# Graph layer: relation weights split into two fp32r halves, message read-outs and early loads moved

## The chip, the cores and the metric

The kernel runs on one core of a Trainium2 chip. A core has TensorE (PE; its weight loads are shown as PEld), VectorE (DVE), ScalarE (ACT), GpSimd (POOL) and SyncE (SP), which run side by side and wait for each other by semaphores. The metric is the device time of one execution in microseconds (us). The kernel before takes 724.4 us, the median of 3 runs (724.38 to 724.44).

## The reference

x has 50,000 nodes of 256 features, in fp32; 12,500 edges, sorted by destination, have a source, a destination and one of 8 types. A relational graph layer is computed on normed rows and added to x:

```
h   = relu(layernorm(x))
seg = dst * 8 + edge_type
mean[n, r] = mean of h[src] over the edges with destination n and type r (0 without edges)
out = x + relu(sum over r of mean[n, r] @ W[r]  +  h @ W_root  +  bias)
```

W is 8 x 256 x 256, W_root 256 x 256. Only a node that is some edge's destination has a message term; all nodes have the root term.

## The kernel before, in words

Nodes go through in 98 steps of 512 (four tiles of 128 rows, in two pairs). A step's pair of tiles is a "job". Every job goes the same way: statistics (bn, L613, VectorE), their square root (deviations, L518, ScalarE), reciprocal and scaled mean (scales, L621 and L623, VectorE), the norm with relu into h (norm, L530, two ScalarE instructions), four transposes into PSUM (turn, L1003, TensorE), a copy out of PSUM (evacuate, L538, ScalarE), the matmuls (product, L1014 to L1047, TensorE), and a read-out of psO (finish, L848, VectorE). There are two buffers of h, of psT and of hT, and four of psO.

Precision: a "split" job evacuates into hT_a, rounded to fp32r, and VectorE subtracts to get the rest, hT_b (split, L841). With the weights in two parts as well (wr_a and wr_b for W_root), three terms are multiplied: hT_a by wr_a, hT_a by wr_b, hT_b by wr_a, four matmuls of 128 x 256 each. A job that isn't split multiplies hT by fp32 weights; an fp32 matmul is two passes in the trace. The bias comes by a bf16 matmul (L1031), or, in a "seeded" job, by a ScalarE copy of bias_two into psO ahead of the product (seed, L551).

Stages, with the steps in each:

- PRE (4) and SORT (10): VectorE ranks the edges by type (first_tasks); GpSimd (lanes, L440) and VectorE (tiles1, L704) make one-hot tiles, and TensorE multiplies them (permute, L987), which gives gidx, the list of sources sorted by type. LINK (6): the gathers of messages begin.
- MSG (18): each step has five jobs in the order EDEDE. An E job is a pair of edge tiles, gathered into gs by GpSimd's indirect DMAs (L446). Its product is h of the sources times W[r], where r is one type per tile: types_of (L1007) loads six packed types into a register of TensorE, and the matmul's weight address is worked out from it. E jobs are not split: 8 fp32 passes from w_sb. VectorE copies psO back to gs (L857), and SyncE writes six tiles of messages to DRAM (L395). At the end of steps 0 to 13 of this stage VectorE does one of msg_tasks (L829), index work on the destinations.
- BRIDGE (4), AGG (25, order EDED): messages are gathered back by destination (L460) and joined into the root products of the destination rows in orow by a selection matrix (join, L1049). ROOT (31): dense jobs only.

The order on each engine is written out by hand. VectorE in a message step, for each job: split of the next job, after the first job scales, finish of this job, then statistics for the step after next, and after the last job the task. ScalarE, for each job: evacuate, seed of the next job, norm of the job after next; deviations after the first. TensorE: transposes of the next job, then the product of this one. SyncE issues the first loads in one list (L358 to L376), then for each step the store of x, the messages and the next load. SBUF that only the early work uses (pre) lies under orow; free_after_sort (L251) says how many of orow's 100 blocks can be gathered before it is free, here 46.

## Time and profile before

| | |
|---|---|
| median of 3 runs | 724.4 us |
| profiled execution, its own time | 725.88 us |
| its span, first to last instruction | 724.1 us |
| PE, PEld, DVE, ACT, POOL busy | 680.3, 640.3, 641.2, 591.4, 453.8 us |
| mean granted TensorE clock | 0.988 |
| HBM read, written | 101.34 MB, 78.56 MB |

All times below are of the one profiled execution; the span leaves out what lies ahead of the first and behind the last instruction. An instruction's duration reaches to its end, and the next one on the same engine often starts before that, so rates are read from starts. The idle time in brackets is the engine's, and what follows the arrow is what ended it.

### The profile page before, as it was taken

The numbers are of one execution on the slowest core, as the hardware profiler recorded it, in microseconds if no ns is written. First come the engines' busy times: TensorE is split into PE (matmuls) and PEld (weight loads), VectorE is DVE, ScalarE is ACT, GpSimd is POOL, SyncE is SP. The second block draws the span as 40 slices with busy tenths as digits, with TensorE's granted clock in tenths as the row PEclk, the third lists the DMA queues.
The fourth block names the chain that finished last, engine by engine and source line by source line (L and its number), as shares of the span: only waits on it lengthen the run. The fifth ranks groups of instructions, "written<-read, shape, count | busy, mean of one in ns | idle before, by whom it ended". The sixth has DMA issues, their size and how long they took to land.

```text
span 724.1 us, 15868 instructions
## 1 busy us (share of the span) xinstructions
PE 680.3 (94%) x5021; PEld 640.3 (88%) x5021; DVE 641.2 (89%) x1381; ACT 591.4 (82%) x1257; POOL 453.8 (63%) x519
## 2 busy tenths in 40 slices
PE   4899998899999999998999999999999999999990
PEld 3789998799898889997899999999999999999990
DVE  6999999788989998769999999999999889999980
ACT  4566688788887878888888898888888889999970
POOL 2099927545877777746777777777677776522221
PEclk9999999999999999999999999999999999999996
DMA  6854559778778778978777787777776779999741
GB/s 188 302 208 169 175 202 330 251 225 282 261 258 274 249 255 246 331 261 304 269 233 247 229 247 245 235 250 251 238 230 216 244 237 340 336 308 303 256 172 51
DMA packets 68902, 179.38 MB, mean 248 GB/s; under 512 B 10493, under 2 KB 27544, under 8 KB 68822
## 3 DMA queue, kind: packets, MB, share of 16 engines
q1 hardware_dynamic: 48870, 125.79, 51.6%
q0 software_dynamic: 19536, 51.79, 22.7%
q8 instruction: 43, 0.70, 0.4%
q10 hardware_dynamic: 416, 0.79, 0.3%
q14 instruction: 37, 0.30, 0.1%
HBM read 101.34 MB, written 78.56 MB: 248 GB/s over the span
## 4 chain that ended last, share of the span: by engine, by line
PE 74%; DVE 19%; issue 2%; ACT 2%; DMA 1%; POOL 0%; SPq 0%; POOLq 0%; DVEq 0%
PE psO L1042 40%; PE psT L1003 15%; PE psO L1026 11%; PE psO L1055 6%; DVE raw L613 4%; DVE xr L853 3%; DVE tiles L704 3%; PE psO L1031 2%; DVE hT_b L845 2%; DMA xr<-in_x_dram 1%; ACT h L530 1%; PE psR L992 1%; DVE gs L857 1%; DVE back L766 1%; DVE rank L763 1%
## 5 line engine op out<-in xcount | busy, mean ns | idle before, releaser
L530 ACT ACTIVATE h<-xr,nmean,rstd 128x256 f32<-128x256 f32 x392 | 212.3, 590 | 31.6 <-DVE nmean L623 31.2
L1003 PE MATMUL psT<-ident,h 128*128 128x128 f32 x1200 | 182.2, 275 | 11.5 <-ACT h L530 11.1
L1042 PE MATMUL psO<-wr_a,hT_a 128*128 128x256 f32 x912 | 172.1, 310 | 0.0
L1003 PEld LDWEIGHTS psT<-ident,h 128*128 128x128 f32 x1200 | 145.3, 142 | 28.5 <-issue 10.4
L845 DVE TENSOR_TENSOR hT_b<-psT,hT_a 128x512 fp32r<-128x512 f32 x228 | 155.3, 681 | 16.3 <-ACT hT_a L538 15.5
L1042 PE MATMUL psO<-wr_a,hT_b 128*128 128x256 f32 x912 | 148.2, 285 | 10.7 <-DVE hT_b L845 10.5
L502 POOL DMA_INDIRECT out_dram<-orow,oidx x99 | 97.5, 984 | 92.1 <-issue 48.4
L446 POOL DMA_INDIRECT gs<-in_x_dram,gidx x108 | 110.1, 1020 | 61.2 <-issue 31.7
L853 DVE SCALAR_TENSOR_TENSOR xr<-psO,xr 128x512 f32<-128x512 f32 x196 | 133.7, 682 | 16.2 <-PE psO L1042 15.4
L1042 PE MATMUL psO<-wr_b,hT_a 128*128 128x256 f32 x912 | 145.5, 282 | 0.0
L538 ACT ACTIVATE hT_a<-psT 128x512 fp32r<-128x512 f32 x228 | 133.3, 585 | 11.4 <-PE psT L1003 9.4
L1042 PEld LDWEIGHTS psO<-wr_a,hT_b 128*128 128x128 f32 x912 | 124.7, 190 | 14.1 <-DVE hT_b L845 13.8
L613 DVE BATCH_NORM_STATS2 raw<-xr 128x6 f32<-128x512 f32 x196 | 130.0, 697 | 2.7 <-DMA xr<-in_x_dram 2.6
L1042 PEld LDWEIGHTS psO<-wr_a,hT_a 128*128 128x128 f32 x912 | 128.9, 189 | 3.6 <-ACT hT_a L538 0.2
L1042 PEld LDWEIGHTS psO<-wr_b,hT_a 128*128 128x128 f32 x912 | 124.1, 188 | 0.0
L460 POOL DMA_INDIRECT gs<-msgs,midx x100 | 94.8, 948 | 42.6 <-issue 40.7
L452 POOL DMA_INDIRECT orow<-in_x_dram,gidx x100 | 94.7, 947 | 30.5 <-issue 30.5
L1026 PE MATMUL psO<-w_sb,hT 128*128 x432 | 103.3, 382 | 0.0
L559 ACT ACTIVATE psO<-bias_two 128x512 f32<-128x512 f32 x157 | 93.3, 594 | 0.0
L1026 PEld LDWEIGHTS psO<-w_sb,hT 128*128 128x128 f32 x432 | 78.8, 192 | 8.7
L440 POOL TENSOR_SCALAR lanes<-iota_f,coll 128x128 f32<-128x128 f32 x90 | 53.0, 611 | 32.4 <-DVE coll L693 32.4
L530 ACT ACTIVATE h<-orow,nmean,rstd 128x256 f32<-128x256 f32 x100 | 54.4, 592 | 16.6 <-DVE nmean L629 16.6
(171 smaller groups left out, 709.4 us busy)
## 6 DMA issues: line engine op xcount, KB each, us to landing
out_dram<-xr SPq DMA_DIRECT2D x98, 512.0 KB, 3.4
xr<-in_x_dram SPq DMA_DIRECT2D x97, 512.0 KB, 5.9
msgs<-gs SPq DMA_DIRECT2D x18, 768.0 KB, 4.8
smat<-dsts SPq DMA_DIRECT2D x25, 256.0 KB, 5.7
w_sb<-in_L_gnn_W_dram SPq DMA_DIRECT2D x2, 1024.0 KB, 11.7
gs<-in_x_dram,gidx POOLq DMA_INDIRECT x108, 3.9
orow<-in_x_dram,gidx POOLq DMA_INDIRECT x100, 3.9
gs<-msgs,midx POOLq DMA_INDIRECT x100, 4.3
```

What stands on the lines that cost most here:

```text
L446: G.indirect_dma_start(out=gs[:, st.gx + k, :], out_offset=None, in_=x[:, :], in_offset=bass.IndirectOffsetOnAxis(ap=gidx[:, c:c + 1], axi ...
L452: G.indirect_dma_start(out=orow[:, place(b), :], out_offset=None, in_=x[:, :], in_offset=bass.IndirectOffsetOnAxis(ap=gidx[:, TILES + b:TI ...
L460: G.indirect_dma_start(out=gs[:, st.gm + k, :], out_offset=None, in_=msgs[:, :], in_offset=bass.IndirectOffsetOnAxis(ap=midx[:, c:c + 1], ...
L502: G.indirect_dma_start(out=out[:, :], out_offset=bass.IndirectOffsetOnAxis(ap=oidx[:, b:b + 1], axis=0), in_=orow[:, place(b), :], in_offs ...
L530: ins = A.activation(h[j.n % 2][:, c, :], rows1, ACT.Relu, scale=rstd[u][:, t:t + 1], bias=nmean[u][:, t:t + 1])
L538: A.activation(into[j.n % 2][:, :, :], psT[j.n % 2][:, :, :], ACT.Copy).then_inc(hT_ready, 1)
L613: ins = V.bn_stats(raw[st.s % 2][:, 2 * q:2 * q + 2, :].rearrange("p t c -> p (t c)"), rows2.rearrange("p t f -> p f t"))
L845: V.tensor_tensor(hT_b[j.n % 2][:, :, :], psT[j.n % 2][:, :, :], hT_a[j.n % 2][:, :, :].bitcast(F32), ALU.subtract).then_inc(hb_ready, 1)
L853: V.scalar_tensor_tensor(out=rows2, in0=psO[v][:, :, :], scalar=0.0, in1=rows2, op0=ALU.max, op1=ALU.add).then_inc(fin_d, 1)
L1003: ins = nc.tensor.transpose(psT[j.n % 2][:, t * KC + k, :], h[j.n % 2][:, t, k * P:(k + 1) * P], ident[:, :])
L1026: ins = MM(psO[v][:, t, :], hT[u][:, t * KC + k, :], w_sb[:, bass.ds(r * F + k * R * F, F)], start=(t == 0 and k == 0), stop=(t == 1 and k ...
L1042: ins = MM(psO[v][:, t, :], left[u][:, t * KC + k, :], right[:, k, :], start=False, stop=(not j.agg and i == len(terms) - 1 and t == 1 and ...
```

## The change

- W goes into two fp32r halves. It is loaded into w_sb, which now lies in gs (not yet in use then). ScalarE copies it in four parts of 1024 columns into w_a (rounded) during step 1; GpSimd subtracts each part to get w_b, ahead of its lanes. w_a and w_b are early memory under orow, so free_after_sort goes from 46 to 30.
- E jobs of the message stage are split jobs: VectorE's hT_b, and three terms of four fp32r matmuls.
- Of the three E jobs of a message step, ScalarE copies the first two out of psO (take_message), VectorE the third. Who waits for a read-out asks the right semaphore (read_out, edges_done).
- In the message stage only the second dense pair is seeded; the first has the bias matmul.
- In SyncE's list the loads of W come right after bias_two, ahead of x 4 to 8, and the destinations last. bias_agg, its two loads and the memset of its first row go.

```diff
+COPIED = (0, 1)
+WPARTS = 4
-SEEDED = {..., MSG: (0, 1), ...}
+SEEDED = {..., MSG: (1,), ...}
+        w_sb = gs[:, :, :].rearrange("p a b -> p (a b)")[:, 0:KC * R * F]
-        w_sb = pre("w_sb", [P, KC * R * F])
+        w_a = pre("w_a", [P, KC * R * F], F32R)
+        w_b = pre("w_b", [P, KC * R * F], F32R)
...
+        def read_out(eng, j):
+            if j.dense:
+                eng.wait_ge(fin_d, j.d + 1)
+            elif j.copied:
+                eng.wait_ge(fin_c, j.c + 1)
+            else:
+                eng.wait_ge(fin_e, j.e + 1)
+        def edges_done(eng, st):
+            if st.kind == MSG:
+                eng.wait_ge(fin_c, max(j.c for j in st.jobs if j.copied) + 1)
+            eng.wait_ge(fin_e, max(j.e for j in st.jobs if not j.dense and not j.copied) + 1)
...
-            for s in range(2, 5):
+            for s in range(2, 4):
                 load_x(s)
             for t in range(2):
                 sp.dma_start(bias_two[:, t, :], b1.broadcast_to([P, F])).then_inc(s_btwo, 16)
-                sp.dma_start(bias_agg[:, t, :], b1.broadcast_to([P, F])).then_inc(s_btwo, 16)
-            load_list(rowd_i, dst, P + 1, s_ldst)
-            for s in range(5, XRING):
-                load_x(s)
             for k in range(KC):
                 sp.dma_start(w_sb[...], W[:, k * P:(k + 1) * P, :]...).then_inc(s_w, 16)
+            for s in range(4, XRING):
+                load_x(s)
+            load_list(rowd_i, dst, P + 1, s_ldst)
...
+            for c in range(WPARTS):                      # GpSimd, ahead of the lanes
+                pool.wait_ge(s_rounded, c + 1)
+                G.tensor_tensor(w_b[:, part(c)], w_sb[:, part(c)], w_a[:, part(c)].bitcast(F32),
+                                ALU.subtract).then_inc(s_halved, 1)
...
+            def take_message(j):
+                if j and j.copied:
+                    act.wait_ge(prods, j.n + 1)
+                    A.activation(edge_x(j.step, j.pair), psO[j.n % PSLOTS][:, :, :], ACT.Copy).then_inc(fin_c, 1)
+            def round_weights(c):
+                act.wait_ge(s_w, 16 * KC)
+                A.activation(w_a[:, part(c)], w_sb[:, part(c)], ACT.Copy).then_inc(s_rounded, 1)
...
                     if pl.job(j.n + 2):
                         norm(pl.job(j.n + 2))
+                    take_message(pl.job(j.n - 1))
+                    if st.s == 1:
+                        for c in (2 * i, 2 * i + 1):
+                            round_weights(c)
...
             def finish(j):
+                if j.copied:
+                    return
...
-                    for t in range(2):
-                        r = types_now[2 * j.pair + t]
-                        for k in range(KC):
-                            ins = MM(psO[v][:, t, :], hT[u][:, t * KC + k, :], w_sb[:, bass.ds(r * F + k * R * F, F)], ...)
+                    for i, (left, right) in enumerate(((hT_a, w_a), (hT_a, w_b), (hT_b, w_a))):
+                        if i == 2:
+                            pe.wait_ge(hb_ready, j.k + 1)
+                        for t in range(2):
+                            r = types_now[2 * j.pair + t]
+                            for k in range(KC):
+                                ins = MM(psO[v][:, t, :], left[u][:, t * KC + k, :], right[:, bass.ds(r * F + k * R * F, F)], ...)
```

## Rows read from the trace of the kernel before

**Rows 1.** the page: busy time of each engine.

```profile
PE 680.3 (94%) x5021; PEld 640.3 (88%) x5021; DVE 641.2 (89%) x1381; ACT 591.4 (82%) x1257; POOL 453.8 (63%) x519
```

**Rows 2.** engines by stage: stretch, its length, busy us (x instructions), clock, DMA.

```profile
37.60:102.00 64.40, 63.18 (x483) 60.64 (x483) 62.84 (x182) 44.48 (x92) 52.18 (x89) 1.00 0.53 184
...
130.30:323.40 193.10, 189.02 (x1238) 173.15 (x1239) 162.73 (x296) 161.34 (x325) 132.99 (x133) 0.99 0.80 263
...
342.90:583.50 240.60, 239.75 (x1849) 227.72 (x1848) 220.54 (x494) 211.80 (x474) 180.81 (x189) 1.00 0.75 239
```

**Rows 3.** timeline of weight loads, message stage: start us, us, group [idle before].

```profile
201.29 0.54 PEld L1042 LDWEIGHTS psO<-wr_a,hT_a 128*128 128x128 f32 x4
...
202.74 0.46 PEld L1003 LDWEIGHTS psT<-ident,h 128*128 128x128 f32 x4
...
203.17 1.60 PEld L1026 LDWEIGHTS psO<-w_sb,hT 128*128 128x128 f32 x8
...
205.33 1.60 PEld L1026 LDWEIGHTS psO<-w_sb,hT 128*128 128x128 f32 x8
```

**Rows 4.** engines in one root step and one message step.

```profile
640.00:643.95 3.95, 3.95 (x36) 3.91 (x34) 3.92 (x9) 3.76 (x10) 0.98 (x1) 1.00 1.05 333
313.20:323.40 10.20, 10.20 (x70) 9.43 (x69) 6.90 (x12) 8.84 (x19) 4.19 (x5) 1.00 0.80 259
```

**Rows 5.** groups by line and shape: xcount, busy us, mean ns, idle before.

```profile
L845 DVE TENSOR_TENSOR hT_b<-psT,hT_a 128x512 fp32r<-128x512 f32 x228 | 155.3, 681 | 16.3 <-ACT hT_a L538 15.5 <-DVE rowe L738 0.2
...
L440 POOL TENSOR_SCALAR lanes<-iota_f,coll 128x128 f32<-128x128 f32 x90 | 53.0, 611 | 32.4 <-DVE coll L693 32.4
...
L857 DVE COPY gs<-psO 128x512 f32<-128x512 f32 x54 | 37.1, 687 | 11.6 <-PE psO L1026 11.4
...
L566 ACT ACTIVATE wr_a<-wr_sb 128x512 fp32r<-128x512 f32 x1 | 0.6, 613 | 0.0
...
L869 DVE MEMSET bias_agg<- 1x512 f32 x1 | 0.5, 485 | 0.2 <-DVE rowpad L684 0.2
```

**Rows 6.** timeline of the message stage, VectorE and GpSimd around one long task.

```profile
183.63 0.95 POOL L446 DMA_INDIRECT gs<-in_x_dram,gidx  x1 [0.30 <-issue]
...
184.51 2.28 DVE L763 TENSOR_TENSOR_SCAN rank<-notfirst,onehot 100x1024 f32<-100x1024 f32 x1
...
184.88 2.67 POOL L446 DMA_INDIRECT gs<-in_x_dram,gidx  x1 [0.30 <-issue]
...
186.83 0.69 DVE L845 TENSOR_TENSOR hT_b<-psT,hT_a 128x512 fp32r<-128x512 f32 x1
```

**Rows 7.** timeline, another long task and the wait behind it.

```profile
216.40 0.55 DVE L778 COPY link_row<-psP 8x400 f32<-8x400 f32 x1
...
219.52 0.65 DVE L845 TENSOR_TENSOR hT_b<-psT,hT_a 128x512 fp32r<-128x512 f32 x1
...
220.23 0.53 PEld L1042 LDWEIGHTS psO<-wr_a,hT_b 128*128 128x128 f32 x4 [1.13 <-DVE hT_b L845]
```

**Rows 8.** waits of the message stage: waiter, releaser, us in total, times, longest.

```profile
PEld psO L1042 <- DVE hT_b L845: 5.2, 7, 1.2
```

**Rows 9.** line 1026: sequencer instructions, ns min/median/max.

```profile
L1026 PEldq FUSED_REGOPS  x216: 46/46/46, 130.9 to 321.2; - x108
```

**Rows 10.** timeline of the first stage, ScalarE and VectorE.

```profile
20.27 1.09 ACT L530 ACTIVATE h<-xr,nmean,rstd 128x256 f32<-128x256 f32 x2 [2.56 <-DVE nmean L623]
...
23.73 0.30 ACT L518 ACTIVATE std<-raw,eps 128x4 f32<-128x4 f32 x1 [0.89 <-DVE raw L613]
...
24.20 1.22 DVE L672 TENSOR_TENSOR rank<-rank,total 100x1024 f32<-100x1024 f32 x1
...
26.71 0.18 DVE L621 RECIPROCAL rstd<-std 128x4 f32<-128x4 f32 x1
```

**Rows 11.** DMA rate in the first stage (last two columns).

```profile
13.80:20.00 6.20, 6.20 (x25) 4.78 (x24) 4.80 (x7) 1.69 (x4) 0.00 (x0) 1.00 0.69 86
...
25.20:32.00 6.80, 5.01 (x27) 3.84 (x25) 6.56 (x12) 2.87 (x7) 0.00 (x0) 1.00 1.09 372
```

More of the change, by code:

```diff
@@ L57, with __init__ @@
 class Job:
-    def __init__(self, n, step, pair, dense, number, k, split, b, seeded):
+    def __init__(self, n, step, pair, dense, number, k, split, b, seeded, copied):
         self.b, self.seeded = b, seeded
+        self.copied = not dense and step.kind == MSG and pair in COPIED
         self.n, self.step, self.pair, self.dense, self.split, self.k = n, step, pair, dense, split, k
         self.d = number if dense else None
-        self.e = None if dense else number
+        self.e = None if dense or self.copied else number - copied
+        self.c = copied
         self.agg = not dense and step.kind == AGG
@@ L100, in __init__ @@
         self.steps = [Step(self, s) for s in range(self.STEPS)]
-        self.jobs, dense, edges, split, seeds = [], 0, 0, 0, 0
+        self.jobs, dense, edges, split, seeds, copied = [], 0, 0, 0, 0, 0
         for st in self.steps:
@@ L107, in __init__ @@
                 count[is_dense] += 1
-                halves = pair in SPLIT[st.kind] if is_dense else st.kind == AGG
+                halves = not is_dense or pair in SPLIT[st.kind]
                 j = Job(len(self.jobs), st, pair, is_dense, dense if is_dense else edges, split, halves,
-                        seeds, pair in SEEDED[st.kind] if is_dense else st.kind == AGG and pair in SEEDED_EDGES)
+                        seeds, is_dense and pair in SEEDED[st.kind], copied)
+                copied += j.copied
                 dense, edges, split = dense + is_dense, edges + (not is_dense), split + halves
@@ L268, in build @@
         s_btwo = sem("s_btwo")
-        s_lane0 = sem("s_lane0")
+        s_rounded = sem("s_rounded")
+        s_halved = sem("s_halved")
         seeds = sem("seeds")
@@ L332, in lanes_on_dve, with part @@
             return c % 8 == 7
-        def last_edge(st):
-            return max(j.e for j in st.jobs if not j.dense) + 1
+        def read_out(eng, j):
[9 more added lines that the diff above has]
+            eng.wait_ge(fin_e, max(j.e for j in st.jobs if not j.dense and not j.copied) + 1)
+        def part(c):
+            wide = KC * R * F // WPARTS
+            return slice(c * wide, (c + 1) * wide)
         def edge_x(st, q):
@@ L484, in _ @@
             pool.wait_ge(s_weights, 1)
-            pool.wait_ge(fin_e, last_edge(pl.step(BRIDGE0 - 1)))
+            edges_done(pool, pl.step(BRIDGE0 - 1))
             pool.sem_inc(fetches, 1)
@@ L488, in _ @@
                 if s >= AGG0 + 1 and s - 1 + ASLOTS < ROOT0:
-                    pool.wait_ge(fin_e, last_edge(pl.step(s - 1)))
+                    edges_done(pool, pl.step(s - 1))
                     pool.sem_inc(fetches, 1)
@@ L497, in _ @@
                 if b % ATILES == 0:
-                    pool.wait_ge(fin_e, last_edge(pl.step(AGG0 + b // ATILES)))
+                    edges_done(pool, pl.step(AGG0 + b // ATILES))
                 steps_needed = G.value_load(need_i[0:1, 1, b:b + 1], min_val=1, max_val=STEPS)
@@ L1018, in product @@
                 if old:
-                    pe.wait_ge(fin_d if old.dense else fin_e, (old.d if old.dense else old.e) + 1)
+                    read_out(pe, old)
                 if j.seeded:
```

29 lines of the change are left out of this document (12 added, 17 removed).

## The prediction, made before the change was run

> **What bounds the kernel now.** I read the busy line of the page first: TensorE 680.3 us of 724.1, VectorE 641.2, ScalarE 591.4 [rows 1]. Three engines are close together, so an average decides nothing and the next view is the table by stage [rows 2]. The reader is to see that the bound changes hands: in the sort stage VectorE is busy for 62.84 of 64.40 us, in the message stage TensorE for 189.02 of 193.10, in the aggregation stage TensorE for 239.75 of 240.60. All that the change does to the matmuls lies in the message stage; its loads, roundings and subtractions lie in the first 37 us.
>
> Then the timeline of the weight loads gives TensorE's unit costs, as differences of starts [rows 3]. A dense pair's twelve fp32r matmuls run from 201.29 to 202.74, 1.45 us; the four transposes to 203.17, 0.43; a message pair's eight fp32 passes with the next transposes take 203.17 to 205.33, 2.16, thus 1.73 without them. A message step of three message and two dense pairs should take 3 x 2.16 + 2 x 1.88 = 10.24 us, and the stretch of an undisturbed one is 10.20 with TensorE busy throughout [rows 4]. That sum closing is the evidence that TensorE alone sets such a step. The root step shows the unseeded pair: 3.95 - 2 x 1.88 = 0.19 for the bias matmul [rows 4].
>
> Last, the waits of the message stage: TensorE's loads for the third term waited 5.2 us for VectorE's hT_b, in 7 waits [rows 8]. They stand behind the long index tasks that VectorE does at the end of a step.
>
> **The change part by part.**
>
> *Message products.* A message pair goes from 1.73 to a dense pair's 1.45 us, 0.28 less; pair 0 of the dense ones loses its seed and pays 0.19. Per step 3 x 0.28 - 0.19 = 0.65, over 18 steps 11.7 us gained, if nothing but TensorE sets the step (9.59 us).
>
> *Register arithmetic.* A message product has 12 matmuls with an offset from a register instead of 4. A fused register instruction takes 46 ns and there are now 216, 4 to a pair [rows 9]. Eight more are at most 0.37 us a pair, none at least, if offsets are kept from one term to the next. They run while earlier matmuls execute: cost 0. Without that cover it is 54 x 0.37 = 20 us, less what dense pairs give back.
>
> *ScalarE.* The undisturbed step has 19 instructions in 8.84 us [rows 4]. One seed goes, two copies come: 20, some 9.3 of 9.59. The root step runs at 3.76 of 3.95 (95%) without TensorE idling, so I take 0. A copy waits for a product; behind it in ScalarE's order stands the next evacuation, for which TensorE waits. Between the evacuation of the following pair and the copy stand two norms, 1.5 us of work at 8.84/19 each, about the length of the product: the wait is nearly nothing. Without this cover see the third rival.
>
> *VectorE.* Each message pair now needs the subtraction for hT_b (681 ns), and two of three lose their copy (687 ns) [rows 5]. From the root step, 3.92 us with six large instructions and about 0.3 of small ones, a large one takes 0.60 start to start. A step had 12 of them (two hT_b, five statistics, five read-outs), now 13: about 8.15 us of 9.59 against 7.55 of 10.24. Undisturbed steps keep TensorE as the bound. Steps with a long task do not. The task at 216.40 ends at 219.52, 3.12 us, and TensorE then waits 1.13 [rows 7]: 2.0 us are free. The one from 184.51 to 186.83 is 2.32 [rows 6]. Eight tasks of step length over 2 us, read in the same way, add up to 21.2 us; 21.2 - 8 x 1.95 = 5.6 agrees with the 5.2 of waits, so the free time is 1.95 per task. After the change VectorE does another hT_b ahead of the last copy, and the two statistics before it push it back: by the order of the code it reaches the task about 0.55 us later against the end of the product, and the third term that waits comes 0.1 earlier. The free time falls to 1.3: 21.2 - 8 x 1.3 = 10.8 us of stalls, 5.6 more than the 5.2 now. Bounds: 0 more (the free time stays) and 11 more (it falls to nearly nothing). I take 5.6, since the same sum reproduces the present waits. Message stage: 11.7 - 5.6 = **6.1 us gained**.
>
> *GpSimd's gathers.* Two gathers start 1.25 us apart [rows 6]; late message steps have 8, 10.0 us. Forecast steps there average above 10, so this hides, but it is a floor for anyone who expects more. The second copy of the weights takes 16 rows of orow's place, so 16 gathers move out of the end of the message stage into aggregation. There a step is 240.60/25 = 9.62 us [rows 2] against 8 gathers in 10.0: 0.4 behind per step over 18 steps instead of 14, 7 us at most, hidden by message gathers that run seven steps ahead. Cost 0.
>
> *Start: loads.* SyncE's queue now has two loads of x and two bias broadcasts ahead of the weights, and x 4 to 8 and the destinations behind. Data: until 13.8 us three x loads, then the four broadcasts crawl, 6.2 us at 86 GB/s, while the weights later flow at 372 [rows 11]. Without one x load (0.52 MB, 1.4 us at 372) and half the broadcasts: 13.8 - 1.4 + 3.1 = 15.5; 2.1 MB of weights take 5.6 us: 21.1, or 24.2 if two broadcasts take as long as four. I take 22.5, nearer the low end since the slowest of the DMA engines sets the landing. The x loads and stores behind them come some us later than now, the destinations are first read in the message stage: 0.
>
> *Start: ScalarE.* It is free for the roundings at 21.4 (20.27 + 1.09) [rows 10] and stands still until 22.5. A rounding of 1024 columns costs between the 0.61 us that 512 take [rows 5] and twice that; I take 1.0, nearer to twice. Two to 24.5, evacuation and two norms 1.5 to 26.0, two to 28.0, the deviations 0.3 (they take 0.30 at 23.73 now): 28.3. VectorE wants them for the reciprocal at 26.71 [rows 10]: **1.6 late**; bounds 0 (21.1, 0.61 each) and 4.2 (24.2, 1.23 each). VectorE is the bound from here through the sort stage, so it carries through. The memset that goes gives back **0.5** (485 ns) [rows 5].
>
> *Start: GpSimd.* A subtraction over 1024 columns on GpSimd isn't in the trace. Below: VectorE's 681 ns for 512, twice, 1.4. Above: the nearest GpSimd row, 53.0/90 = 0.59 for 128 columns, eight times, 4.7, though part of that is fixed per instruction. I take 2.5. Four of them from 23.5 end near 33.5, ahead of the first lanes, for which GpSimd now waits 32.4 us idle [rows 5], that is until about 36.8: hidden; at 4.7 it would be 5.5 late. Beside them VectorE works on rank (24.20, 1.22 us) [rows 10] and can be held by the shared path: a gather of 0.95 took 2.67 while a scan ran [rows 6], here the other way round. Between 0 and one full subtraction each (10); I take **1.0**, as most of VectorE's work there reads PSUM or one operand. Start in all: 1.6 - 0.5 + 1.0 = **2.1 us lost**.
>
> The Trainium skill (SBUF - State Buffer, Who interferes with whom) says that a VectorE instruction with two SBUF inputs and a GpSimd one that reads SBUF lock each other out for the whole instruction. The stretched gather agrees as far as it goes; by that rule alone the start would cost up to 10 us, the second rival. It also has a price (GPSIMD Engine Reference, Elementwise - side-by-side cycle accounting): 4497 ns for 2048 columns of a two-input add, an estimate of 2.2 for 1024, by which the sum would be the same within 0.3 us.
>
> **Sum.** The profiled execution took 725.88 us with a span of 724.1; the median is 724.4. 6.1 - 2.1 = 4.0 off the span is 720.1, off the median **720.4 us**.
>
> **The rivals.**
> 1. *The start hides and tasks stall as now or a little more.* For it: ScalarE idles 2.56 us before 20.27 [rows 10], and the lower bounds of all start terms are near 0. Against: VectorE has no slack there. With a hidden start 724.4 - 6.1 - 0.5 = 717.8; with unchanged stalls as well 724.4 - 11.7 - 0.5 = 712.2, which the gathers' 10.0 us a step lifts to about 715.
> 2. *Slower: GpSimd's subtractions hold VectorE.* One mechanism, in the first 37 us: each locks VectorE's rank work out for its length, four times 2.5, and ScalarE's 1.6 is inside it. Start cost 10 - 0.5 = 9.5, result 724.4 - 6.1 + 9.5 = 727.8; it turns slower where the start costs over 6.1. For it: the stretched gather. Against: much of VectorE's work there has one operand in PSUM, and in the sort stage both run side by side with VectorE at 62.84 busy of 64.40 [rows 2].
> 3. *ScalarE becomes the bound.* If each of the two copies waits 0.45 us for its product, the step is 9.3 + 0.9 = 10.2, as now, and stalls and start remain: 724.4 + 5.6 + 2.1, less what a stalled step covers, about 728. For it: 97% busy. Against: the root step's 95%.
> 4. *The change's third of the matmul time is not there*, as register instructions hold TensorE's queue: a gain of 0.28 against a price of up to 0.37 a pair, 54 x 0.09 + 18 x 0.19 = 8 lost, with stalls hidden in it and the start 734. Against: 46 ns each beside 120 ns a matmul.
>
> **How the numbers follow.** Forecast (718.5 to 723.5) 0.53, start hidden 0.18, start hidden and stalls unchanged 0.07, held VectorE 0.11, ScalarE 0.07, registers 0.04. About 0.2% (1.45 us) is what a measurement of this kernel tells from no change. Of the forecast 0.04 and of the second rival 0.04 lie within it. With 0.02 of the third: faster 0.49 + 0.25 = 0.74, same 0.10, slower 0.07 + 0.05 + 0.04 = 0.16. The range runs from the hidden start with few stalls, 715, to the near side of the second rival, 726; the forecast's own is 718.5 to 723.5.
>
> **What would show it.** Undisturbed message steps of 9.6 us with twelve fp32r matmuls in 1.45; TensorE's waits for hT_b near 11 us; the deviations for step 3 released by the weights, and the reciprocal now at 26.71 one to four us later; GpSimd's four subtractions ended before the first lanes. Wrong if undisturbed message steps stay above 10, if the waits for hT_b stay near 5, or if the sort stage starts within 0.5 us of now.

## The result, and the profile after

The kernel after takes 723.19 us in the median of 14 runs, the kernel before beside it 724.42: the ratio is 0.9979, with a 95% interval of 0.9969 to 0.9989. The forecast was a gain of 4.0 us; 1.2 came. The profiled execution of the kernel after took 723.6 us with a span of 721.8, which is 2.3 us under the span before; so some 1.1 us of the gain that the table below shows is not in the medians: the profiled execution of the kernel before ran 1.5 us over its median.

Where the time went is read from the stages. Each step ends with its last product on TensorE; the table gives the length of each stage from those ends in the two traces.

| stage | before | after | difference | forecast |
|---|---|---|---|---|
| first (steps 0 to 3) | 37.6 | 42.95 | +5.3 | +2.1 |
| sort | 64.4 | 64.3 | -0.2 | 0 |
| link | 28.3 | 28.5 | +0.3 | 0 |
| message | 193.1 | 185.2 | -7.9 | -6.1 |
| all behind | 400.7 | 400.9 | +0.2 | 0 |

So the message stage gave 1.8 us more than was forecast, and the first stage took two thirds of it back. The page of the kernel after (busy time, share of the span, instructions; it answers [rows 1]):

```profile
PE 669.0 (93%) x5255; PEld 642.0 (89%) x5255; DVE 654.3 (91%) x1398; ACT 603.8 (84%) x1279; POOL 463.6 (64%) x523
```

VectorE went from 641.2 to 654.3 us. By stage (busy time of each engine, granted clock, DMA share, GB/s; it answers [rows 2], and its last line is an undisturbed message step, which answers [rows 4]):

```profile
0.00:42.90 42.90, 25.64 (x115) 20.30 (x115) 35.11 (x67) 23.08 (x44) 15.82 (x28) 0.96 0.66 233
...
135.70:320.90 185.20, 176.82 (x1473) 174.11 (x1473) 170.36 (x313) 169.32 (x343) 116.83 (x117) 0.99 0.80 262
292.10:301.75 9.65, 9.65 (x84) 9.56 (x82) 8.49 (x16) 9.44 (x20) 4.98 (x6) 1.00 0.99 333
```

The undisturbed message step is 9.65 us with TensorE busy throughout and ScalarE at 9.44: the forecast said 9.59 and 9.3. In the message stage as a whole TensorE is no longer busy from end to end (176.82 of 185.20, where it was 189.02 of 193.10), which is the stalls that the forecast charged. The timeline of the weight loads (start, us, engine, line, operation, out<-in) gives the message pair itself, as [rows 3] did before:

```profile
204.93 0.54 PEld L1067 LDWEIGHTS psO<-w_a,hT_a 128*128 128x128 f32 x4
...
206.36 0.46 PEld L1041 LDWEIGHTS psT<-ident,h 128*128 128x128 f32 x4
206.79 0.59 PEld L1067 LDWEIGHTS psO<-w_a,hT_a 128*128 128x128 f32 x4
```

From 204.93 to 206.36 is 1.43 us for the twelve matmuls; then the transposes, 0.43. The waits of the message stage (in total, times, longest), and from the timeline one place of this wait, behind the task that [rows 7] showed with 1.13 us:

```profile
PEld psO L1084 <- DVE hT_b L887: 9.9, 8, 1.9
```

```profile
221.62 0.53 PEld L1084 LDWEIGHTS psO<-wr_a,hT_b 128*128 128x128 f32 x4 [1.86 <-DVE hT_b L887]
```

The wait went from 5.2 us [rows 8] to 9.9 (forecast: near 11), and at this place from 1.13 to 1.86.

Now the first stage, which answers [rows 10]: ScalarE, GpSimd and VectorE on the same clock.

```profile
22.63 2.00 ACT L597 ACTIVATE w_a<-gs 128x1024 fp32r<-128x1024 f32 x2 [1.49 <-DMA gs<-in_L_gnn_W_dram]
...
26.00 1.99 ACT L597 ACTIVATE w_a<-gs 128x1024 fp32r<-128x1024 f32 x2
27.89 0.29 ACT L548 ACTIVATE std<-raw,eps 128x4 f32<-128x4 f32 x1
...
23.77 11.26 POOL L462 TENSOR_TENSOR w_b<-gs,w_a 128x1024 fp32r<-128x1024 f32 x4 [19.42 <-ACT w_a L597]
...
23.96 3.23 DVE L714 TENSOR_TENSOR rank<-rank,total 100x1024 f32<-100x1024 f32 x1
27.23 3.27 DVE L715 TENSOR_TENSOR rank<-rank,onehot 100x1024 f32<-100x1024 f32 x1
30.53 0.18 DVE L663 RECIPROCAL rstd<-std 128x4 f32<-128x4 f32 x1
30.75 1.97 DVE L665 SCALAR_TENSOR_TENSOR nmean<-raw,rstd 128x4 f32<-128x4 f32 x1
...
33.24 1.95 DVE L718 TENSOR_REDUCE rowp<-rank 100x128 f32<-100x1024 f32 x1
```

The weights land at 22.6 (forecast 22.5) and the deviations stand at 28.18 (27.89 + 0.29; forecast 28.3). The rows to look at are VectorE's: the rank addition took 1.22 us before [rows 10] and takes 3.23 now, with no wait noted beside it. The multiplication behind it and the small nmean (1.97 us; 0.16 in the kernel before) are stretched in the same way, and all three lie inside GpSimd's 11.26 us of subtractions. The reciprocal and the reduction between and behind them are not stretched.

### The profile page after: what moved, and what is told of

Same layout as the page of the kernel before. It is cut to its first block, busy times and chain, and to the rows that moved or that the text cites. A ratio compares the mean times of both kernels' runs of the same rounds, so it can differ in the third digit from the quotient of the medians.

```text
span 721.8 us, 16666 instructions
## 1 busy us (share of the span) xinstructions
PE 669.0 (93%) x5255; PEld 642.0 (89%) x5255; DVE 654.3 (91%) x1398; ACT 603.8 (84%) x1279; POOL 463.6 (64%) x523
## 3 DMA queue, kind: packets, MB, share of 16 engines
q0 software_dynamic: 19536, 51.79, 23.5%
## 4 chain that ended last, share of the span: by engine, by line
PE 70%; DVE 22%; issue 3%; ACT 2%; DMA 1%; POOL 0%; SPq 0%; POOLq 0%; DVEq 0%; ACTq 0%
PE psO L1084 39%; PE psT L1041 14%; PE psO L1067 7%; DVE raw L655 6%; PE psO L1097 6%; DVE xr L897 4%; DVE tiles L746 3%; DVE hT_b L887 3%; PE psO L1073 3%; DMA xr<-in_x_dram 1%; ACT h L560 1%; DVE back L808 1%; DVE rank L805 1%; PE psR L1030 1%; ACT hT_a L568 1%
## 5 line engine op out<-in xcount | busy, mean ns | idle before, releaser
L887 DVE TENSOR_TENSOR hT_b<-psT,hT_a 128x512 fp32r<-128x512 f32 x282 | 192.1, 681 | 24.6 <-ACT hT_a L568 23.4
L568 ACT ACTIVATE hT_a<-psT 128x512 fp32r<-128x512 f32 x282 | 165.8, 588 | 21.3 <-PE psT L1041 18.3
L1084 PE MATMUL psO<-wr_a,hT_a 128*128 128x256 f32 x912 | 174.2, 313 | 0.0
L1041 PEld LDWEIGHTS psT<-ident,h 128*128 128x128 f32 x1200 | 143.6, 142 | 25.1 <-issue 10.2
L1084 PEld LDWEIGHTS psO<-wr_a,hT_a 128*128 128x128 f32 x912 | 130.5, 190 | 4.3 <-ACT hT_a L568 0.2
L588 ACT ACTIVATE psO<-bias_two 128x512 f32<-128x512 f32 x139 | 82.9, 596 | 0.0
L1097 PE MATMUL psO<-gs,smat 128*128 128x256 f32 x200 | 59.4, 378 | 0.9 <-DVE gs L926 0.9
L560 ACT ACTIVATE h<-gs,nmean,rstd 128x256 f32<-128x256 f32 x108 | 58.6, 593 | 0.2 <-DVE nmean L665 0.2
```

Of the source, the lines that this page charges most:

```text
L560: ins = A.activation(h[j.n % 2][:, c, :], rows1, ACT.Relu, scale=rstd[u][:, t:t + 1], bias=nmean[u][:, t:t + 1])
L568: A.activation(into[j.n % 2][:, :, :], psT[j.n % 2][:, :, :], ACT.Copy).then_inc(hT_ready, 1)
L887: V.tensor_tensor(hT_b[j.n % 2][:, :, :], psT[j.n % 2][:, :, :], hT_a[j.n % 2][:, :, :].bitcast(F32), ALU.subtract).then_inc(hb_ready, 1)
L1041: ins = nc.tensor.transpose(psT[j.n % 2][:, t * KC + k, :], h[j.n % 2][:, t, k * P:(k + 1) * P], ident[:, :])
L1084: ins = MM(psO[v][:, t, :], left[u][:, t * KC + k, :], right[:, k, :], start=False, stop=(not j.agg and i == len(terms) - 1 and t == 1 and ...
L1097: MM(psO[j.n % PSLOTS][:, c, :], smat[st.nth % 2][:, b % ATILES, :], gs[:, st.gm + b % ATILES, :], start=False, stop=True, skip_group_chec ...
```

## The experiments

Theory 1: GpSimd's subtractions, which read SBUF, hold VectorE's instructions that take two operands from SBUF, and this is the first stage's extra loss. Rival A: ScalarE's roundings are. For the message stage the theory is that VectorE's free time behind a long task sets the stalls.

All medians, ratios to the kernel before (interval of 95%), and the stage that the experiment is about:

| kernel | us | ratio | what to look at |
|---|---|---|---|
| GpSimd only writes | 719.5 | 0.9932 (0.9918 to 0.9945) | first stage 39.15 |
| GpSimd copies | 720.3 | 0.9942 (0.9929 to 0.9955) | first stage 39.4 |
| subtractions behind the lanes | 727.2 | 1.0045 (1.0030 to 1.0059) | first 38.85, sort 72.2 |
| roundings later too | 726.7 | 1.0027 (1.0014 to 1.0040) | first 36.9, sort 73.2 |
| 16 parts in the first stage | 721.9 | 0.9958 (0.9945 to 0.9971) | first stage 40.8 |
| three copies by ScalarE | 720.6 | 0.9946 (0.9933 to 0.9959) | message stage 181.9 |
| one copy by ScalarE | 726.4 | 1.0026 (1.0014 to 1.0037) | message stage 189.5 |
| link stage, 16 parts behind 6 gathers | 724.4 | 1.0003 (0.9989 to 1.0017) | link stage 34.9 |
| three copies, link, 8 parts behind 12 | 723.8 | 0.9994 (0.9983 to 1.0005) | link stage 37.4 |
| the same, 4 parts | 723.4 | 0.9991 (0.9982 to 1.0000) | link stage 36.8 |
| the same, 8 parts, two copies | 726.5 | 1.0042 (1.0028 to 1.0055) | link stage 37.4 |
| the same, 16 parts, three copies | 717.2 | 0.9910 (0.9885 to 0.9934) | link stage 33.2 |
| three copies, link, 8 parts behind 6 | 721.0 | 0.9950 (0.9936 to 0.9964) | link stage 35.3 |
| three copies, parts between gathers | 716.9 | 0.9895 (0.9879 to 0.9911) | link stage 31.5 |
| three copies, 16 parts in the first stage | 718.7 | 0.9910 (0.9895 to 0.9926) | both gains |

The first two leave out the second half of the relation weights: they tell what holds VectorE, and are no kernels to use. Each ratio's kernel before was run again beside it (medians of 724.1 to 724.2 us). The stages are read from one profiled execution each. The first stage of eight of these kernels that do the same work in it (neither roundings nor subtractions) ends anywhere from 35.9 to 37.6 us, so a single difference of less than about 1 us between first stages tells nothing by itself.

### GpSimd writes, but does not read

```diff
-                G.tensor_tensor(w_b[:, part(c)], w_sb[:, part(c)], w_a[:, part(c)].bitcast(F32),
-                                ALU.subtract).then_inc(s_halved, 1)
+                G.memset(w_b[:, part(c)].bitcast(F32), 0.0).then_inc(s_halved, 1)
```

> The kernel after with each of GpSimd's four subtractions of the first stage replaced by a memset of the same 128x1024 part of w_b, behind the same wait (left out: the second half of the relation weights is zero). Theory 1 (the subtractions read SBUF and hold VectorE's two-input instructions): the two rank instructions are back at about 1.22 us each and the scale instruction behind them at 0.16, the first stage ends some 4 us earlier than in the kernel after (38.5 to 39.5 instead of 42.9), about 719 us. Rival A (the stage is late because ScalarE's roundings of W delay its deviations): those are unchanged, so the stage still ends near 42.9, 723 us. Rival B (any GpSimd work at that place holds VectorE, also one that only writes): 721 to 723.

719.5 us. The same stretch of the timeline, GpSimd and VectorE:

```profile
23.63 1.90 POOL L462 MEMSET w_b<- 128x1024 f32 x2 [19.27 <-ACT w_a L596]
...
23.50 1.21 DVE L713 TENSOR_TENSOR rank<-rank,total 100x1024 f32<-100x1024 f32 x1
24.75 1.23 DVE L714 TENSOR_TENSOR rank<-rank,onehot 100x1024 f32<-100x1024 f32 x1
28.16 0.18 DVE L662 RECIPROCAL rstd<-std 128x4 f32<-128x4 f32 x1 [2.19 <-ACT std L547]
28.37 0.16 DVE L664 SCALAR_TENSOR_TENSOR nmean<-raw,rstd 128x4 f32<-128x4 f32 x1
```

The first memset starts beside the rank addition and does not stretch it. Rival A alone would have left the stage at 42.9; it ends at 39.15. The memsets are GpSimd work in the same place, so work that only writes does not hold VectorE either (rival B). Nor is it the granted clock: over the first stage it is 0.96 in both, where it is 1.00 in the kernel before. A second thing is to be seen in the third VectorE row: without the hold, VectorE now stands idle for 2.19 us until ScalarE's late deviations come. So of the 5.86 us that the three instructions were stretched by in the kernel after (2.01 + 2.04 + 1.81), some two lay over a wait that was there anyway, and 42.95 - 39.15 = 3.8 is what the hold costs.

### GpSimd reads one operand

```diff
+                G.tensor_copy(w_b[:, part(c)], w_sb[:, part(c)]).then_inc(s_halved, 1)
```

> The kernel after with each of GpSimd's four subtractions replaced by a copy, which reads one SBUF operand where the subtraction reads two (left out: w_b holds a copy of the weights instead of the second half). Theory 1 with any read holding VectorE: the rank instructions stay well over 1.22 us, each up to the copy's length, 720 to 723 us. Theory 1 with only the two-input GpSimd instruction holding it: as the write-only variant, 719 us. Rival A: 723 us with the rank instructions at 1.2.

720.3 us. VectorE's rows:

```profile
24.44 1.82 DVE L713 TENSOR_TENSOR rank<-rank,total 100x1024 f32<-100x1024 f32 x1
26.29 1.94 DVE L714 TENSOR_TENSOR rank<-rank,onehot 100x1024 f32<-100x1024 f32 x1
28.68 0.18 DVE L662 RECIPROCAL rstd<-std 128x4 f32<-128x4 f32 x1 [0.44 <-ACT std L547]
28.89 0.26 DVE L664 SCALAR_TENSOR_TENSOR nmean<-raw,rstd 128x4 f32<-128x4 f32 x1
```

A read of one operand holds VectorE too, by 0.60, 0.72 and 0.10 us. A copy takes 1.04 us where nothing is beside it, nearly the length of a memset (0.95), so it is the read that makes the difference. The cost is small here because VectorE had 2.19 us to wait for ScalarE anyway, of which 0.44 are left.

The Trainium skill (SBUF - State Buffer, Who interferes with whom) says that a VectorE instruction with two SBUF inputs contends with a GpSimd instruction that reads SBUF and not with one that only writes it, and that a reduction never does. The three traces agree: 3.23 us beside subtractions, 1.82 beside copies, 1.21 beside memsets, and the reduction 1.95 in the kernel after against 1.93 where only memsets ran.

### The subtractions, then the roundings, out of the first stage

The loop of the four subtractions goes behind the loop of the one-hot lanes and ahead of the gathers:

```diff
-            for c in range(WPARTS):
-                pool.wait_ge(s_rounded, c + 1)
...
             for b in range(BLOCKS):
                 if not lanes_on_dve(b // BATCH):
...
+            for c in range(WPARTS):
+                pool.wait_ge(s_rounded, c + 1)
...
             def gather_x(st):
```

> The kernel after with GpSimd's four subtractions moved behind its one-hot lanes, into the 14 us in which it waits before the gathers (about 95 to 109). Theory 1: the first stage ends at 38.5 to 39.5 instead of 42.9, and nothing is given back, since VectorE's instructions there read PSUM or one SBUF operand: about 719 us; a subtraction undisturbed takes under 2.8 us. Rival A (ScalarE's roundings are the delay): no change, 723 us. Rival C (the price moves with the subtractions): the last two SORT steps are 2 to 5 us longer, 721 to 723 us.

and, on top of it,

```diff
-                    if st.s == 1:
-                        for c in (2 * i, 2 * i + 1):
-                            round_weights(c)
+                    if st.s in (5, 6):
+                        round_weights(2 * (st.s - 5) + i)
```

> The subtractions behind the lanes, as in the variant before, and ScalarE's four roundings of W moved from step 1 into steps 5 and 6. Theory 1 puts most of the first stage's loss on the subtractions, and some 1.1 to 1.6 us of it on the roundings: about 1.5 us less than the variant that moves only the subtractions, 717.5 us, the first stage ending 37 to 38. Rival A: this variant alone gets the loss back, 718, where the variant before stays at 723. If the roundings cost nothing in the first stage, both are equal.

727.2 and 726.7 us. The first stage behaves as theory 1 said: 38.85 without the subtractions, 36.9 without the roundings as well. That gives the roundings' price, 38.85 - 36.9 = 1.9 us (forecast 1.6; a small part of it may be the clock, 0.96 with the roundings in the first stage and 1.00 without), and with both gone the stage is 0.7 shorter than before. Of this, 0.4 lies behind the rank addition, where the memset went (from the rank addition to VectorE's first one-hot row it is 12.98 us before and 12.56 here; forecast 0.5); the rest lies ahead of it and is no more than such stages differ by. The medians differ by 0.5 only, as in the trace of the second kernel the sort stage is 1.0 longer and the first message step, at a lower clock, 1.3. But the hold moved along with the subtractions, as rival C had it, and cost more than before. Of the kernel with the subtractions alone moved, GpSimd and VectorE at the end of the lanes (the first row stands amid the lanes):

```profile
77.36 1.47 DVE L746 TENSOR_SCALAR tiles<-iota_f,colq,cols_ 128x108 f32<-128x108 f32 x5
...
90.88 9.26 POOL L469 TENSOR_TENSOR w_b<-gs,w_a 128x1024 fp32r<-128x1024 f32 x4
...
90.43 7.46 DVE L746 TENSOR_SCALAR tiles<-iota_f,colq,cols_ 128x108 f32<-128x108 f32 x5
...
98.02 2.14 DVE L665 SCALAR_TENSOR_TENSOR nmean<-raw,rstd 128x4 f32<-128x4 f32 x1
100.08 0.68 DVE L897 SCALAR_TENSOR_TENSOR xr<-psO,xr 128x512 f32<-128x512 f32 x1
100.68 1.30 DVE L746 TENSOR_SCALAR tiles<-iota_f,colq,cols_ 128x108 f32<-128x108 f32 x5
```

Five one-hot rows take 1.47 us beside the lanes (the first row), 1.30 with nothing beside them (the last) and 7.46 here, and the nmean 2.14 instead of 0.16: 8.1 us together, and the step is 14.14 us instead of 6.23, 7.9 more. I had expected no loss, since these rows have one data operand in SBUF. That was wrong: they are held all the same. A subtraction takes 9.26/4 = 2.3 us here; in the kernel after, the four took 11.26, so the rank instructions there held GpSimd in turn. The Trainium skill (SBUF - State Buffer, Who interferes with whom) names copy, cast and the tensor-scalar form among the operations that can take the shared port in a two-port mode; this trace agrees. That an operand in PSUM escapes is shown by the next kernel, where such a row (at 29.06) takes 0.68 us amid the subtractions, as it does without them.

### Smaller parts in the first stage

```diff
+GPARTS = 16
...
-            for c in range(WPARTS):
+            for c in range(GPARTS):
+                wide = KC * R * F // GPARTS
```

> The kernel after with GpSimd's subtractions in the first stage as there, but in 16 parts of 256 columns instead of 4 of 1024. Theory 1 (VectorE's instruction waits for the one GpSimd instruction that runs): the holds shrink with the part, to 0.6 to 0.9 us for each of the three held instructions instead of 2.0, 2.0 and 1.8, so the first stage ends at about 40 to 41 instead of 42.9: 720 to 721.5 us. If the hold lasts as long as GpSimd has work queued: 723 us, as with four parts.

721.9 us, the first stage 40.8. VectorE's rows:

```profile
23.78 1.71 DVE L718 TENSOR_TENSOR rank<-rank,total 100x1024 f32<-100x1024 f32 x1
25.52 1.63 DVE L719 TENSOR_TENSOR rank<-rank,onehot 100x1024 f32<-100x1024 f32 x1
28.40 0.73 DVE L669 SCALAR_TENSOR_TENSOR nmean<-raw,rstd 128x4 f32<-128x4 f32 x1
29.06 0.68 DVE L901 SCALAR_TENSOR_TENSOR xr<-psO,xr 128x512 f32<-128x512 f32 x1
...
31.98 0.65 DVE L724 TENSOR_SCALAR rowp_i<-rowp_i 100x128 int32<-100x128 int32 x1
```

Each held instruction loses 0.4 to 0.6 us instead of 2.0, but GpSimd is busy for longer (12.98 us), so more small instructions meet a part. The loss against the write-only kernel is 40.8 - 39.15 = 1.6 us instead of 3.8: the unit of the hold is here the one GpSimd instruction that runs.

### One copy and three copies by ScalarE

```diff
-COPIED = (0, 1)
+COPIED = (0, 1, 2)
```

> The kernel after with all three message pairs of a step copied by ScalarE (COPIED has 0, 1 and 2), so none by VectorE. Stall theory (the steps with a VectorE task behind them are late because VectorE has too little free time left): those steps get 0.6 us each back, some 5 us over the stage, while ScalarE's work per message step goes from 9.3 to about 9.9 us and becomes the bound of the undisturbed steps (9.5 to about 9.9, some 3 us over nine of them): 721 to 724 us. If VectorE's free time does not matter, only the loss is seen: 726 to 730 us.

and in another kernel `COPIED = (0,)`:

> The kernel after with one message pair of a step copied by ScalarE and two by VectorE. Stall theory: VectorE's 8.5 to 8.9 us in an undisturbed step go to some 9.2, the undisturbed steps stay at 9.5 to 9.6, but each step with a task behind it is about 0.6 us later: 729 us (some ten tasks). If VectorE's free time does not matter: unchanged, 723 us, or slightly less, as ScalarE has more room.

With three, 720.6 us. The seven message steps with a long task behind them, which had gained next to nothing (0.25 us together from before to after), are 0.58 to 0.65 shorter each, 4.2 together; the wait, and then two undisturbed steps by engine, of this kernel:

```profile
PEld psO L1085 <- DVE hT_b L888: 5.5, 7, 1.3
```

```profile
288.44:297.96 9.52, 9.52 (x83) 9.46 (x82) 7.70 (x15) 9.52 (x21) 7.38 (x8) 1.00 0.93 249
297.96:307.84 9.88, 9.82 (x84) 9.59 (x83) 7.07 (x13) 9.66 (x21) 0.00 (x0) 1.00 0.82 316
```

The wait for hT_b falls from 9.9 to 5.5 us. On the other side ScalarE is now busy for 9.52 of 9.52, and some of the undisturbed steps stretch, as the second row here to 9.88; over ten they lose 0.7 us. That this is ScalarE as the bound, the third rival of the prediction beginning with the third copy, is likely but not shown: no wait of TensorE for ScalarE is noted in these steps.

With one copy, 726.4 us (729 expected): the wait for hT_b is 11.9 us and the message stage 4.3 longer than with two copies, but not by 0.6 in each step. Two steps take 2.0 more each and the others 0 to 0.5. One of the two with one copy, and the same step of the kernel after (the clock is the third number from the end):

```profile
238.47:251.74 13.27, 11.46 (x84) 11.19 (x82) 12.20 (x22) 8.96 (x19) 10.33 (x10) 0.87 0.72 234
```

```profile
239.06:250.29 11.23, 9.89 (x84) 9.61 (x82) 10.95 (x21) 9.49 (x20) 8.79 (x8) 1.00 0.78 260
```

In both steps that jump the granted clock fell to its lower level, 1.2 GHz, for some 3.4 us by the mean (0.87 and 0.88), right behind a wait of TensorE for hT_b of 1.8 and 2.1 us (1.3 and 1.7 in the kernel after, without a fall); four message matmuls that take 0.63 us take 1.05 there. So of each jump some 0.4 to 0.5 us is the longer wait, and the other 1.5 goes with the clock; whether the wait brought the fall was not tried. With three, two and one copies the waits are 5.5, 9.9 and 11.9 us: VectorE's load sets them, though the last difference is smaller than was expected.

### The subtractions in the link stage

In the link stage VectorE mostly reads PSUM, or statistics of one operand. For these kernels the weights go into the last 16 tiles of the gather buffer, the roundings stay in steps 5 and 6, and the subtractions stand in GpSimd's order behind the gathers of the first message step, or of the first two (`MSG0 + 2` in the last edit).

```diff
-        w_sb = gs[:, :, :].rearrange("p a b -> p (a b)")[:, 0:KC * R * F]
+        w_sb = gs[:, :, :].rearrange("p a b -> p (a b)")[:, GTILES * F - KC * R * F:GTILES * F]
...
+                if s == MSG0 + 1:
+                    for c in range(GPARTS):
```

> Roundings in steps 5 and 6 as before; W put into the last 16 tiles of the gather buffer, and GpSimd's subtractions, in 16 parts of 256 columns instead of 4 of 1024, behind the gathers of the first message step (about 112 to 124), where VectorE reads PSUM or one operand but for some small instructions. Theory 1: the first stage ends near 37 as where the roundings were moved, the SORT steps are undisturbed (6.2 and 6.4 to the last), each small two-input instruction in LINK waits for one part at most (0.6 to 0.9 us, four or five of them, not all on the path): 716 to 718.5 us, under both kernels. If any place of the subtractions costs its whole length of some 9 us: 722 us or more.

724.4 us, missed. The holds came as expected, some 0.3 to 0.5 us each (timeline of VectorE):

```profile
113.09 0.46 DVE L770 SCALAR_TENSOR_TENSOR packs<-tile_type 1x54 f32<-1x54 f32 x1
...
115.68 0.56 DVE L669 SCALAR_TENSOR_TENSOR nmean<-raw,rstd 128x4 f32<-128x4 f32 x1
```

```profile
DVE raw L659 <- DMA gs<-in_x_dram,gidx: 3.8, 1, 3.8
```

But a chain of small held instructions adds up (the step is 2.9 longer), and the gathers of the second message step, now behind 11.1 us of subtractions, came late: the last row, from the view of waits, is VectorE's statistics waiting for them, in a step of 10.1 us instead of 5.75. So the subtractions went behind twelve gathers, in 8 and in 4 parts and with two and three copies:

> Roundings in steps 5 and 6, W in the last 16 tiles of the gather buffer, GpSimd's subtractions in 8 parts of 512 columns behind the gathers of the first two message steps (about 118 to 128), all three message pairs copied by ScalarE. Theory 1 with the stall theory: first stage to about 37, SORT and LINK of 64.3 and 28.5 to 30 us, message stage of some 182 us as with three copies; the rest as in the kernel after: about 715 us, 714 to 717. If the second half of the weights is now late for the first message step, or a gather is: 718 to 721 us, seen as a wait in the first two or three message steps.

> As the variant of 8 parts with three copies, but in 4 parts of 1024 columns. Theory 1: in 118 to 128 VectorE has two or three small two-input instructions (nmean), each held for at most one part, up to 2.3 us instead of 1.2, not all on the path: 0 to 2.5 us more than with 8 parts, 715 to 718 us. If the size of the part does not matter where VectorE reads PSUM: equal to the variant with 8 parts.

> As the variant of 8 parts, but with two copies by ScalarE and one by VectorE, as in the kernel after. If the two gains are independent: some 3 us more than with three copies, as between the kernel after and its variant with three (723.2 against 720.6): 718 us. That is the kernel after with only the place of its roundings and subtractions changed, and 5 us under it by theory 1.

723.8, 723.4 and 726.5 us: missed by some 8. In the kernel of 8 parts, GpSimd and VectorE:

```profile
118.03 9.84 POOL L499 TENSOR_TENSOR w_b<-gs,w_a 128x512 fp32r<-128x512 f32 x8
...
118.57 9.32 DVE L670 SCALAR_TENSOR_TENSOR nmean<-raw,rstd 128x4 f32<-128x4 f32 x1
```

One instruction over four columns was held for 9.32 us, to the end of the series, past seven places between parts. In the kernel of 4 parts it was 8.75. The gain of the third copy was the same here as alone, 726.5 - 723.8 = 2.7.

Three more kernels asked what makes a hold last for one part or for the whole series: 16 parts behind twelve gathers, 8 parts behind six, and parts with a gather between each two.

```diff
             def gather_x(st):
                 for k in range(MTILES):
+                    if st.nth == 1:
+                        halve(k)
```

> As the variant of 8 parts with three copies and the subtractions behind twelve gathers, but in 16 parts of 256 columns. If the place decides (what VectorE executes when the series begins): again one hold through the whole series, now 11 us, 724 to 726 us. If the size of the part decides: holds of 0.4 to 0.7 us as with 16 parts behind six gathers, 715 to 717 us.

> 8 parts of 512 columns with three copies, behind six gathers, the place where 16 parts held each small instruction for 0.3 to 0.5 us. If the place decides: holds of at most 1.2 us each and the wait for late gathers as there (about 4 us), 720 to 722 us. If the size of the part decides: one instruction is held through the series, some 9 us, 726 us or more.

> As the variant of 8 parts with three copies, but six of the parts stand one by one between the gathers of the second message step, and two behind them. If the long hold needs GpSimd's reads to follow each other directly: VectorE's small instruction is held for one part at most (1.2 us), LINK takes 28.5 to 31 us and the whole 715 to 718. If it is held until the last of the parts, whatever stands between them: some 15 us of hold, 728 us or more.

717.2, 721.0 and 716.9 us. The 721.0 lies where "the place decides" had it, but by another way: one long hold, not several short ones. Of the kernel with 16 parts behind twelve gathers one VectorE row, and of the kernel with gathers between the parts GpSimd and VectorE:

```profile
122.79 4.67 DVE L670 SCALAR_TENSOR_TENSOR nmean<-raw,rstd 128x10 f32<-128x10 f32 x1
```

```profile
112.38 1.30 POOL L474 TENSOR_TENSOR w_b<-gs,w_a 128x512 fp32r<-128x512 f32 x1
113.84 0.98 POOL L482 DMA_INDIRECT gs<-in_x_dram,gidx  x1 [0.16 <-issue]
114.84 1.27 POOL L474 TENSOR_TENSOR w_b<-gs,w_a 128x512 fp32r<-128x512 f32 x1
...
113.12 0.63 DVE L775 SCALAR_TENSOR_TENSOR packs<-tile_type 1x54 f32<-1x54 f32 x1
...
114.20 1.95 DVE L783 CAST packs_i<-packs 1x18 int32<-1x18 f32 x1
...
120.18 0.83 DVE L674 SCALAR_TENSOR_TENSOR nmean<-raw,rstd 128x4 f32<-128x4 f32 x1
```

With 16 parts the nmean at 122.79 was held to the end of the series (127.4), the rest of one part and six more; with 8 parts behind six gathers a pack instruction was held for 6.77 us, again to the end of its series. So neither the size of the part nor the place decides alone: 16 parts held for one part in one kernel and to the end in another. What does decide was not settled. With a gather between the parts nothing took longer than 1.95 us. That one, a cast of 18 numbers (0.16 us in the kernel of 8 parts behind six gathers), began while a gather ran and lasted to the end of the subtraction behind it, so the gathers are not without effect on it. This order gives 716.9 us, 1.05% under the kernel before (interval 0.89 to 1.21%), the lowest median, though not told apart from the 717.2. Its link stage still loses 3.2 us, most of it at the pack chain.

### Whether the two gains add up

> The subtractions at their place in the first stage in 16 parts of 256 columns, and all three message pairs copied by ScalarE. If the two gains add up (721.9 with the parts alone, 2.6 us for the third copy): 719.3 us. If the third copy's gain came from another stage's alignment: 721 to 722 us.

718.7 us: they do (expected 719.3). Had the third copy's gain come from elsewhere, 721 to 722 was expected. This kernel is the kernel after with the third copy and with 16 parts in place of 4.

## Why the prediction was wrong

*Message products: right.* The ten undisturbed steps shortened by 0.49 to 0.73 us, 0.64 in the mean, where 0.65 was worked out.

*Stalls: right mechanism, priced a little too high.* The seven steps behind long tasks kept their length (between -0.06 and +0.01 us). Had they gained 0.65 as the others did, that would have been 4.3 more, so the added stalls cost 4.3 where 5.6 was taken; the wait itself is 9.9 us instead of 10.8. The third copy, with which the wait falls to 5.5 us, showed that VectorE's load behind the task sets them.

*First message step: not foreseen.* It shortened by 1.24 us, about twice the share of a step. Some 0.7 of that is the change's, as in other steps; the remaining 0.5 goes at least in part with the place of a stretch at the lower clock, see below. With 6.4 from the ten steps, 0.25 from the seven and 1.24 here the stage's 7.9 is complete.

*Register arithmetic and ScalarE: right.* The twelve matmuls with offsets from registers take 1.43 us, and ScalarE's 9.44 in a step (9.3 forecast) bind nothing.

*Loads, roundings, the memset: right within 0.3 us.* The weights landed at 22.6 for 22.5; the roundings cost 1.9 for 1.6; the memset gave 0.4 for 0.5. A subtraction takes 2.3 us where 2.5 was taken, and the four end at 35.0, ahead of the lanes, as forecast.

*GpSimd holds VectorE: the step that failed.* The term was "I take **1.0**, as most of VectorE's work there reads PSUM or one operand", between 0 and 10. It measured 3.8 against the write-only kernel and 4.1 against the kernel with the subtractions moved away, 2.8 to 3.1 more than forecast; the medians say the same (723.2 and, write-only, 719.5). The first stage's loss is then 1.9 for the roundings, 4.1 for the hold and 0.7 back, 5.3 in all, which closes because all three are differences of the same stage ends. With 1.0 in place of the 4.1 the median would have come out near 720, as forecast, but that is partly luck: the message stage gave 1.8 more than its term, and 1.1 of that gain is not in the medians. By the same luck the measured 723.2 still lies within the forecast's 718.5 to 723.5. Two errors lie in the reason. It counted instructions by kind, but the rank instructions stand just where the subtractions start, and they have both operands in SBUF: [rows 10] shows the first of them at 24.20, when the first subtraction was forecast for 23.5. And it passed over the length of a hold: an instruction waits for the rest of the GpSimd instruction, up to 2.3 us, however short it is itself.

*The second rival* had the mechanism, and its price of four times 2.5 us was too high: only three VectorE instructions of the kind that is held came while the four subtractions ran, each lost about 2.0, and 2 us of that lay over ScalarE's delay. Its evidence against, that in the sort stage both engines run side by side, was misread: a busy time holds the time in which an instruction is held. GpSimd's lanes there are 0.59 us each [rows 5] and stretch five one-hot rows from 1.30 to 1.47 us; with subtractions of 2.3 us at that place the same rows took 7.46.

*The first, third and fourth rivals* did not come. The start did not hide, TensorE did not wait for registers, and ScalarE bound nothing with two copies.

## What to carry to other kernels

An elementwise instruction on GpSimd that reads SBUF is not free because GpSimd is idle: look up which instructions VectorE executes in that stretch, and charge each that reads two SBUF operands, or is a copy, cast or scalar form over SBUF, with the rest of the GpSimd instruction, or of the whole series if several stand back to back. Cutting such work into small parts made it cheaper at the same place (3.8 to 1.6 us in the first stage), and putting gathers between the parts kept the holds short. Moving it to where VectorE mostly reads PSUM did not make it free: the few small instructions there that read SBUF were held, and each link stage of these kernels lost 3 us or more. And where work is moved into a gap, see which later gathers or loads stand behind it in that queue.

## What the runs showed of the hardware that was not expected

A VectorE instruction of four columns was held for 9.32 us by eight GpSimd instructions in a row. The Trainium skill (SBUF - State Buffer, Who interferes with whom) says that whoever issues first has the shared pair for the whole instruction; in the first and sort stages the traces agree (2.0 us behind subtractions of 2.3), while here the loser was passed over seven times.

The granted clock explains part of the first message step, read from that step's window in the kernel before, the kernel after, the kernel in which GpSimd copies and the write-only kernel (length, busy times, then the clock as the third number from the end):

```profile
130.30:142.60 12.30, 11.97 (x70) 10.92 (x71) 7.84 (x13) 9.35 (x19) 7.94 (x9) 0.86 0.70 241
```

```profile
135.73:146.80 11.07, 10.94 (x84) 10.93 (x84) 8.15 (x13) 9.21 (x19) 8.36 (x9) 0.87 0.72 235
```

```profile
131.93:143.53 11.60, 11.26 (x84) 11.25 (x84) 8.35 (x14) 9.41 (x19) 8.51 (x9) 0.85 0.72 250
```

```profile
131.73:141.99 10.26, 9.92 (x84) 9.77 (x84) 8.36 (x14) 9.42 (x19) 7.75 (x9) 1.00 0.78 253
```

By the mean of 0.86 some 3.4 us of the first ran at the lower level of 1.2 GHz, some 2.9 of the second, some 3.5 of the third and none of the fourth, which has the same matmuls as the second and third and is 0.8 and 1.3 us shorter. The first and the third have the same share at the lower level and differ by 0.7, about what the change gives in the other steps. In the second the stretch at the lower level began before the step did (the last link step ahead of it is 0.2 longer than before), which accounts for part of the other 0.5; the rest is not settled. Of the kernels whose first message step has a clock of 1.00, six take 10.3 us and the one with 16 parts behind twelve gathers 10.0. In the link stage ahead of it TensorE is busy for 24.0 to 24.2 of 28.3 to 28.5 us in the kernel before, the kernel after and the write-only one alike, so that does not tell why the lower level falls into this step in some kernels and not in others; that stays open.
